# A fused attention and feed-forward kernel: the weight peaks and scales of pairs 2 to 7 move from the first ten steps of the first head pair to its second half

## The diff under test

In unit 0 the six weight peaks stand at steps 16, 18, ... 26 (before: 1 to 6), the reduction and the scales at steps 28 and 29 (before: 8 and 9), and the three parts of pair 2's weights at steps 31, 34 and 38 (before: 11, 30 and 38). The work itself and all other units stay the same.

```diff
-W_STEPS = [11, 30, 38]
+W_STEPS, W_STEPS_0 = [11, 30, 38], [31, 34, 38]
+W_PEAK_STEP, W_CHAIN_STEPS = 16, [28, 29]
...
     if m == 0:
         for k, p in enumerate(range(FIRST_W, PAIRS)):
-            steps[k + 1].append(("w_peak", 0, p))
-        steps[8].append(("peaks", 0, 1 + 3 * FIRST_W, 1 + 3 * PAIRS))
-        steps[9].append(("scales", 0, 1 + 3 * FIRST_W, 1 + 3 * PAIRS))
+            steps[W_PEAK_STEP + 2 * k].append(("w_peak", 0, p))
+        steps[W_CHAIN_STEPS[0]].append(("peaks", 0, 1 + 3 * FIRST_W, 1 + 3 * PAIRS))
+        steps[W_CHAIN_STEPS[1]].append(("scales", 0, 1 + 3 * FIRST_W, 1 + 3 * PAIRS))
     if m + FIRST_W < PAIRS:
-        for k, i in enumerate(W_STEPS):
+        for k, i in enumerate(W_STEPS if m else W_STEPS_0):
             steps[i].append(("w_part", m, m + FIRST_W, k))
```

## The program it belongs to

```python
q, k, v = (jnp.einsum('bsd,dhk->bshk', x, W) for W in (W_Q, W_K, W_V))
scores = jnp.einsum('bqhc,bshc->bhqs', q, k) / sqrt(64)
probs = softmax(where(causal_mask, MASK_FILL, scores))
z = jnp.einsum('bhqs,bshc->bqhc', probs, v)
x = layernorm(x + jnp.einsum('bqhc,chd->bqd', z, W_out) + b_out)
h = layernorm(x) * ln_gamma + ln_beta
x = layernorm(x + 0.5 * (silu(h @ w1 + fc1_bias) @ w2 + fc2_bias))
```

## Baseline

| | before |
|---|---|
| median of 3 runs | 1759.3 us (1758.61 to 1762.43) |
| span of the profiled execution | 1757.1 us |
| PE busy | 1684.1 us, 96% |
| DVE (VectorE) busy | 1433.2 us, 82% |
| ACT (ScalarE) busy | 1496.4 us, 85% |
| POOL (GpSimd) busy | 1356.1 us, 77% |
| PE busy tenths in 40 slices | 4799999999999999999999999999999998899997 |

### Its profile

The page is one execution under the profiler, slowest core; times in us unless marked ns, Lnnn a source line. Parts: engine busy times, 40 slices in busy tenths (PEclk is TensorE's granted clock), DMA queues, the critical chain, the costliest instruction groups (busy, mean ns, idle before and its releaser), DMA issues.

```text
span 1757.1 us, 54055 instructions
## 1 busy us (share of the span) xinstructions
PE 1684.1 (96%) x21839; PEld 1153.6 (66%) x21839; DVE 1433.2 (82%) x3368; ACT 1496.4 (85%) x3169; POOL 1356.1 (77%) x833
## 2 busy tenths in 40 slices
PE   4799999999999999999999999999999998899997
PEld 2466666666666666666666666666666666677765
DVE  7978888878888887878798989898878773888885
ACT  4599999999999999999998999999999995355355
POOL 3498989898989898989897989898989896233233
PEclk9999999999999999999999999999999999999999
DMA  4004020202020212132212020202111242032220
GB/s 138 13 14 110 14 62 14 61 16 56 20 56 17 58 17 59 17 107 89 59 17 58 17 59 18 59 17 56 20 52 24 56 143 82 23 138 73 85 73 25
DMA packets 113209, 91.83 MB, mean 52 GB/s; under 512 B 73152, under 2 KB 100032, under 8 KB 111808
## 3 DMA queue, kind: packets, MB, share of 16 engines
q1 hardware_dynamic: 112960, 88.38, 18.7%
HBM read 33.82 MB, written 20.97 MB: 31 GB/s over the span
## 4 chain that ended last, share of the span: by engine, by line
PE 73%; ACT 14%; issue 4%; DVE 4%; POOL 3%; DMA 1%; SPq 1%; DVEq 0%; ACTq 0%
PE psum L1130 12%; PE psum L1013 10%; PE psum L983 10%; PE psum L1017 10%; PE psum L954 7%; PE psum L1041 6%; PE psum L1039 6%; PE psum L1043 5%; ACT p_parts L685 5%; ACT p_full L686 5%; PE psum L968 4%; POOL p_parts L581 2%; PE psum L1019 1%; ACT qa L671 1%; DMA ka<-ka 1%
## 5 line engine op out<-in xcount | busy, mean ns | idle before, releaser
L581 POOL TENSOR_TENSOR p_parts<-p_full,p_parts 128x1024 f16<-128x1024 f32 (+1 forms) x640 | 1162.0, 1844 | 196.1 <-ACT p_full L686 194.1
L685 ACT ACTIVATE p_parts<-psum 128x512 f16<-128x512 f32 (+3 forms) x1280 | 724.9, 566 | 62.4 <-PE psum L1017 35.5
L686 ACT ACTIVATE p_full<-psum 128x512 f32<-128x512 f32 (+3 forms) x1280 | 731.9, 574 | 0.0
L752 DVE TENSOR_REDUCE row_max<-psum 128x1 f32<-128x512 f32 x768 | 484.6, 682 | 15.9 <-PE psum L983 12.6
L1039 PE MATMUL psum<-v,p_parts 128*128 128x65 f16 x4352 | 487.1, 193 | 7.3 <-POOL p_parts L581 4.5
L1041 PE MATMUL psum<-v,p_parts 128*128 128x64 f16 x4352 | 488.5, 194 | 0.0
L1043 PE MATMUL psum<-v,p_parts 128*128 128x65 f16 x4352 | 486.1, 192 | 0.0
L1039 PEld LDWEIGHTS psum<-v,p_parts 128*128 128x128 f16 x4352 | 406.5, 97 | 82.8 <-POOL p_parts L581 11.2
L1041 PEld LDWEIGHTS psum<-v,p_parts 128*128 128x128 f16 x4352 | 402.6, 97 | 70.0
L1013 PE MATMUL psum<-qa,ka 128*128 128x512 f16 (+3 forms) x1280 | 443.6, 347 | 3.8 <-ACT p_full L686 3.4
L1017 PE MATMUL psum<-qb,kb 128*128 128x512 f16 (+3 forms) x1280 | 443.4, 347 | 2.8 <-DVE qb L765 2.7
(11 more groups left out here) (147 smaller groups left out, 2538.1 us busy)
## 6 DMA issues: line engine op xcount, KB each, us to landing
zT_dram<-z_T SPq DMA_DIRECT2D x16, 1024.0 KB, 4.6
qb<-qa SPq DMA_DIRECT2D x128, 64.0 KB, 1.9
ka<-ka SPq DMA_DIRECT2D x128, 64.0 KB, 1.9
shared_z<-zT_dram SPq DMA_DIRECT2D x4, 2048.0 KB, 8.5
x_hi<-zT_dram SPq DMA_DIRECT2D x4, 2048.0 KB, 9.5
shared_z<-xT_dram SPq DMA_DIRECT2D x8, 512.0 KB, 7.4
x_lo<-x_dram SPq DMA_DIRECT2D x8, 512.0 KB, 10.0
out_dram<-qa SPq DMA_DIRECT2D x8, 512.0 KB, 3.3
```

Source lines behind the costliest of these rows:

```text
L581: nc.gpsimd.tensor_tensor(p_lo[:, at % NP, cols], p_full[:, at % NP, cols], p_hi[:, at % NP, cols], ALU.subtract).then_inc(probs_split, 1)
L685: nc.scalar.activation(p_hi[:, at % NP, to], lane_bank(a)[:, P * f:QB], ACT.Exp, scale=1.0 / SCORE)
L686: nc.scalar.activation(p_full[:, at % NP, to], lane_bank(a)[:, P * f:QB], ACT.Exp, scale=1.0 / SCORE).then_inc(lane_read, 1)
L752: nc.vector.reduce_max(most, bank, AX.X).then_inc(ring_read, 1)
```

## On the chip

The edit hardly moved the run time (-0.39%).

| | before | after |
|---|---|---|
| median | 1759.3 us (1757.23 to 1763.32, 5 runs) | 1753.25 us (1751.52 to 1755.52, 5 runs) |
| ratio | 1 | 0.9961, 95% interval 0.9948 to 0.9974 |
| span of the profiled execution | 1757.1 us | 1753.7 us |
| PE busy | 1684.1 us | 1684.7 us |
| DVE busy | 1433.2 us | 1425.2 us |

The kernel became faster by 6.05 us (1759.3 - 1753.25). DVE (VectorE) has 8.0 us less busy time with the same number of instructions, so some of them became shorter. The four long operations of the chain (top_diag, scale, qk_power, q_scale) are 2.3 us of that, 4.13 us in all against 6.45 us; the rest is spread over other lines.

A forecast was written before the change was run, and what follows sets the result against it. VectorE was taken to bound the first unit at 50 to 80 us, TensorE from 80 us to attention's end. Idle time -9, clock -2, return +2 sum to -9 us: 1750.3 us, 8 in 10 between 1746 and 1755.5 us.

The forecast's parts named there:

- The place of the gain: First unit, 50 to 80 us: VectorE sets the pace; time saved before 80 us should reach the end of attention.
- The size of the gain: At 50 to 80 us: about 12.5 us off VectorE, 9 of TensorE's 10.5 us idle won, plus about 2 us clock.
- 2 us of clock: Behind the idle stretch, clock 0.74 for 10 us: about 2 of those 2.6 us come back.
- The return: Same work at steps 16 to 29, roughly 92 to 125 us: TensorE expected to lose about 2 us.
- The kind of wait that it named: During the moved chain: TensorE waits for a late ring bank, about 2 us.
- The other side: VectorE's 12.5 us, returned where slack is little, stall TensorE fully; clock falls again, 1761 us; chance of slower 0.03.

## Afterwards

### Why the prediction was right, and two terms of its sum were not

**The place of the gain: right.** The prediction said that VectorE set the pace between 50 and 80 us of the first unit, that TensorE idled behind it, and that taking the six weight peaks and the chain (the reduction, top_diag and the scales) away from there would reach the end, as TensorE is full afterwards. From the end of the prologue to VectorE's negated maxima of block 5, which stand just ahead of step 16, the changed kernel needs 32.3 us where the kernel before needed 46.0 and, in a second profile, 45.0 us. With the chain and the split of pair 2 moved and the peaks left in place, it was 37.0 us. So the chain won 8.0 to 9.0 us, the peaks 4.7 us, and the split nothing (alone it took 1760.67 us against 1759.56 us of before on the same chip).

**The main cause of the outcome.** The change wins because it takes 12.7 to 13.7 us off a stretch where VectorE has no time to spare, and it loses 6.1 us by putting the same work at steps 16 to 29, where VectorE turns out to have too little to spare. The net is 6.6 to 7.6 us at the end of the first unit, and 6.05 us in the medians. Much of what it takes off is not work: the chain's operations are 6 to 18 columns wide and need 0.2 to 0.3 us each, but in the old place four of them took 2.00, 2.13, 1.00 and 1.32 us, since each waited for the GpSimd operation beside it to end, 5.6 us in all. The kernel before with these operations fed from PSUM, and nothing moved, won 7.8 us up to block 5 and took 1752.18 us, ratio 0.9959, against 0.9961 of the change. The peaks, which are work and not waiting, are 4.7 us of the change's gain there.

This agrees with the Trainium skill, page "SBUF — State Buffer", section "Who interferes with whom": VectorE in its two-port mode, or with two SBUF inputs against a GpSimd operation that reads SBUF, shares a port pair with GpSimd, and the one that comes second is blocked for the whole of the other's instruction. The trace agrees to 0.03 us in the ends of the blocked operations, and the operations fed from PSUM ran in 0.16 to 0.28 us beside the same GpSimd operations. The ports themselves no run here shows.

**The size of the gain: too small.** The prediction counted 9 us of TensorE's 10.5 us of idle time and 2 us of clock, 11 in all; 12.7 to 13.7 us came. It read VectorE's 12.5 us from the rows and then capped them by TensorE's idle time. That term was nearly met: TensorE's idle time at 50 to 80 us fell from 10.5 to 1.4 us, by 9.1 us. TensorE also ran slowly behind the idle time: the clock at 80 to 90 us was 0.74 and 0.83 in the two profiles of before and 1.00 in every kernel without that idle time, so all of the 2.6 us that the first of them shows came back, and not 2. The remaining 2.0 us of this pair of profiles the windows don't name.

That the clock falls behind idle time is also what the Trainium skill says, page "TensorE: Matmul & The Clock Gate", section "HAM oscillation — how this bites in real kernels"; the dips at 30 and 50 us, which came and went between profiles of one kernel, show that its place in this stretch isn't fixed.

**The return: the term that was mis-sized.** The prediction charged 2 us for the same work at steps 16 to 29; between block 5 and the store of the unit's outputs it was 6.1 us. The kind of wait that it named came: TensorE waited 1.0 us on top_diag and 1.6 us on VectorE's release behind q_scale, 2.6 us for the chain's two banks. By parts: the peaks 1.4 us, the split about 0.9 us, and the chain 3.8 us. It had read the slack of VectorE at 120 us (3.5 us in ten), but the steps came 8 to 14 us earlier than in the profile of before, and in 80 to 110 us VectorE was then busy 9.92, 9.64 and 9.03 of 10 us, with TensorE 1.0 us idle at 100 us and 1.7 us at 110 us. It had also not seen the waits for GpSimd, which the chain takes along: with PSUM operands the changed kernel loses 3.0 us instead of 6.1 us in that stretch (1750.48 us), and with the chain at steps 33 and 34, where VectorE idles 1.6 us ahead of it, 3.2 us (1748.96 us, ratio 0.9941).

The two errors, about 2 us too little won and 4 us too little lost, partly cancelled, and that was luck: 1750.3 us was forecast and 1753.25 us came, inside the range of 1746 to 1755.5 us.

**The other side.** The forecast's strongest way to a slower kernel was that the returned work stalls TensorE fully and lets the clock fall again. TensorE did stall, 3.6 us in 90 to 120 us, but the clock stayed at 1.00 there, and less than half of the gain went back.

What stays open: the peaks' 1.4 us and the split's 0.9 us come from one profile each, and the split alone changed the time by nothing that its interval shows (ratio 0.9997 to 1.0016). The unit's end is 7.6 us ahead in the pair of profiles, and the span only 3.4 us: the store of the last unit is 6.0 us ahead (1481.9 and 1475.9 us), and the rest falls in the feed-forward part, which the change doesn't touch. The profiled run of the kernel after was the longest of its five, 1755.52 us, so this need not be a steady loss.

### What to carry to other kernels

Before moving work off a full engine, look at why its operations last as long as they do: a 6 to 18 column VectorE operation of 1 to 2 us that ends with a GpSimd operation is a wait, and reading its first operand from PSUM (here 6.6 us for the kernel) can be worth as much as moving it. When work moves later, read the slack of the new place at the step, not at the old time, since the gain itself pulls the steps forward and makes them denser. And a serial chain is best put where its engine already idles just ahead of it: the same chain cost about 3 us less five steps later.

### What the runs showed of the hardware

- A VectorE operation on SBUF operands alone (tensor_scalar on fp32 or int32, or a scalar_tensor_tensor with two SBUF inputs) waited for the GpSimd operation beside it, however small it was: a scale of 0.18 us became 2.13 us, and a q_scale of 0.29 us became 2.06 us. The peak reductions, which read one SBUF operand, stayed at 0.93 to 0.95 us among the same GpSimd operations, and the operations that read PSUM at 0.16 to 0.28 us.
- VectorE's progress from the end of the prologue to its negated maxima of block 5 was the same in the three kernels with peaks and chain late, 32.3 us in each, though their clock at 30 to 40 us was 0.83, 0.66 and 1.00.
